# Scattered experts of a mixture layer: the fourth expert's slot numbers and gathers move ahead of the first scatter

**Profiler page.** How to read it: one execution, slowest core, us unless ns; L and a number is a source line. 1 busy time by engine, 2 the same in 40 slices (tenths; PEclk the granted TensorE clock), 3 DMA queues, 4 the chain that set the end, 5 groups by cost and what they waited for, 6 DMA issues and landing times.

```text
span 315.6 us, 5625 instructions
## 1 busy us (share of the span) xinstructions
PE 264.8 (84%) x2026; PEld 167.6 (53%) x2026; DVE 197.7 (63%) x624; ACT 139.2 (44%) x271; POOL 121.8 (39%) x155
## 2 busy tenths in 40 slices
PE   0997886699999999884589999999999999997840
PEld 0656533347888877671124455544444456875630
DVE  2567699837888554465898778765454857562214
ACT  1444342025555565322327767688627323333410
POOL 5867154888554430015121111120010074687740
PEclk9999679855999999987559999999999999999995
DMA  7943668147988889554525533008501011111164
GB/s 195 310 139 127 188 138 163 23 39 85 152 171 167 174 186 176 113 99 123 146 66 137 138 70 70 4 8 296 185 2 33 0 38 27 35 46 48 46 174 133
DMA packets 24079, 35.26 MB, mean 112 GB/s; under 512 B 3452, under 2 KB 15892, under 8 KB 23701
## 3 DMA queue, kind: packets, MB, share of 16 engines
q1 hardware_dynamic: 20595, 29.53, 34.9%
q0 software_dynamic: 2176, 4.26, 10.9%
q10 hardware_dynamic: 1282, 1.12, 1.4%
HBM read 24.09 MB, written 8.52 MB: 103 GB/s over the span
## 4 chain that ended last, share of the span: by engine, by line
PE 52%; DVE 16%; issue 13%; DMA 8%; POOL 6%; ACT 3%; ACTq 0%; SPq 0%; DVEq 0%; POOLq 0%
PE bank L911 47%; DVE score L1857 3%; POOL expert_rows L662 2%; DVE pbuf L1588 2%; POOL xg L609 2%; DMA packc<-in_packc 2%; DMA xg<-normalised,slot_token 1%; PE bank L1241 1%; DMA big<-q_parts 1%; DVE xn L1466 1%; DMA frbuf<-expert_rows 1%; DMA expert_rows<-vaug,srow 1%; POOL rstd L559 1%; DMA q_parts<-parts 1%; PE bank L1364 1%
## 5 line engine op out<-in xcount | busy, mean ns | idle before, releaser
L1857 DVE TENSOR_REDUCE score<-bank 128x2 f32<-128x512 f32 x64 | 41.9, 687 | 12.9 <-PE bank L911 12.1
L609 POOL DMA_INDIRECT xg<-normalised,slot_token x32 | 38.1, 1190 | 24.1 <-PE bank L1057 11.8
L860 ACT ACTIVATE pbuf<-bank 128x512 f32<-128x512 f32 x64 | 37.0, 597 | 15.5 <-PE bank L911 15.2
L559 POOL TENSOR_TENSOR rstd<-veps,mhalf 128x4 f32<-128x4 f32 (+1 forms) x10 | 9.0, 900 | 63.3 <-DVE veps L1458 61.1
L911 PE MATMUL bank<-ks,big 128*128 128x256 bf16 x128 | 28.8, 316 | 5.3 <-DVE score L1857 3.7
L911 PE MATMUL bank<-big,ks 128*128 128x256 bf16 x128 | 24.6, 279 | 0.4 <-ACT pbuf L860 0.4
L662 POOL DMA_INDIRECT expert_rows<-vaug,srow x18 | 18.8, 1047 | 12.1 <-DVE vaug L1821 8.1
L911 PEld LDWEIGHTS bank<-ks,big 128*128 128x128 bf16 x128 | 9.5, 103 | 24.1 <-DVE score L1857 13.8
L624 POOL CAST nmp<-score 128x16 bf16<-128x16 f32 x8 | 1.6, 198 | 48.8 <-DVE score L1857 48.8
L1588 DVE TENSOR_TENSOR pbuf<-rk,iota_s 128x4096 bf16<-128x4096 bf16 (+1 forms) x10 | 18.5, 1855 | 2.7 <-DMA xg<-normalised,slot_token 2.6
L653 POOL DMA_INDIRECT xg<-normalised,sslot x12 | 11.6, 964 | 21.4 <-DVE sslot L1804 18.0
(11 more groups left out here) (235 smaller groups left out, 570.0 us busy)
## 6 DMA issues: line engine op xcount, KB each, us to landing
big<-in_w SPq DMA_DIRECT2D x8, 704.0 KB, 7.5
big<-in_w SPq DMA_DIRECT2D x8, 384.0 KB, 8.8
big<-in_ew SPq DMA_DIRECT2D x12, 256.0 KB, 5.9
ks<-k_parts SPq DMA_DIRECT2D x2, 1024.0 KB, 10.3
big<-ks SPq DMA_DIRECT2D x8, 256.0 KB, 4.9
big<-q_parts SPq DMA_DIRECT2D x8, 256.0 KB, 4.1
k_parts<-parts SPq DMA_DIRECT2D x2, 768.0 KB, 4.6
q_parts<-parts SPq DMA_DIRECT2D x8, 192.0 KB, 2.4
```

The source lines that it names most:

```text
L559: pool.tensor_tensor(out=rstd[:, cs], in0=veps[:, cs], in1=mhalf[:, 0:n], op=ALU.pow).then_inc(ln_rstd, 1)
L609: pool.indirect_dma_start(out=xg[:, g % 2, j, :], out_offset=None, in_=xn_dram, in_offset=bass.IndirectOffsetOnAxis(ap=slot_token[:, g % N ...
L860: a.activation(prob1[:, e % NPROB, :], bank[2 + e % 2][:, :], ACT.Exp).then_inc(a_exp, 1)
L1857: v.tensor_reduce(nm1[:, c, 2 * hp:2 * hp + 2], bank[m % 2][:, :].rearrange("p (h k) -> p h k", h=2), X, ALU.max, negate=True).then_inc(a_ ...
```

**Old kernel.**

| | us |
|---|---|
| median of 3 runs (lowest, highest) | 316.47 (314.93, 317.19) |
| profiled execution, own time | 317.77 |
| its span in the profile | 315.6 |
| TensorE matmul busy | 264.8 (84%) |
| VectorE busy | 197.7 (63%) |
| ScalarE busy | 139.2 (44%) |
| GpSimd busy | 121.8 (39%) |
| 18 scatter issues (L662), busy | 18.8 |
| 12 of the 18 gather issues of the sparse experts (L653, group into xg), busy | 11.6 |

**Reference program.**

```python
capacity = max(1, int(T * CAPACITY_FACTOR / E))
probs_full = jax.nn.softmax(xt @ Wr, axis=-1)
topv, topi = jax.lax.top_k(probs_full, TOPK)
topv = topv / jnp.sum(topv, axis=-1, keepdims=True)
onehot = jax.nn.one_hot(topi, E, dtype=x.dtype)
rank = jnp.cumsum(onehot, axis=0)
keep = (rank <= capacity).astype(x.dtype) * onehot
w = jnp.einsum('tk,tke->te', topv, keep)
h = jax.nn.gelu(jnp.einsum('td,edf->etf', xt, W1) + b1[:, None, :], approximate=False)
y = jnp.einsum('etf,efd->etd', h, W2) + b2[:, None, :]
out = jnp.einsum('te,etd->td', w, y)
```

**Patch.** The fourth sparse expert (number 3) gets its slot numbers and indices at step 81, right after the dense experts' last output matmuls, and its gather is issued with the first three, ahead of the first scatter; GpSimd then alternates a scatter of expert i with a gather of expert i + 4. On TensorE later slot numbers follow an expert's outputs and no longer precede them. On VectorE the one-hots of expert i + 4 come before the bias and the weighted rows of expert i, and its values after them. The buffers and the instructions stay the same; the wait for one-hots has its constant written out.

```diff
-NUMBERS_STEP = {76: 0, 77: 1, 78: 2}
-VALUES_AT = {76: 0, 77: 1, 78: 2}
-AHEAD = 3
+NUMBERS_STEP = {76: 0, 77: 1, 78: 2, 81: 3}
+VALUES_AT = {76: 0, 77: 1, 78: 2, 81: 3}
+AHEAD = 4
@@ sparse_numbers (TensorE)
-                pe.wait_ge(s_oh, AHEAD + i + 1 if i < AHEAD else 2 * (i + 1))
+                pe.wait_ge(s_oh, 3 + i + 1 if i < 3 else 2 * (i + 1))
@@ TensorE, loop over the sparse experts
                 if i + 1 < ES:
                     sparse_transposes(i + 1)
+                sparse_outputs(i)
                 if i + AHEAD < ES:
                     sparse_numbers(i + AHEAD)
-                sparse_outputs(i)
@@ VectorE, loop over the sparse experts
             for i in range(ES):
+                if i + AHEAD < ES:
+                    sparse_onehots(i + AHEAD, 0)
+                    sparse_onehots(i + AHEAD, 1)
                 sparse_bias(i)
+                sparse_weighted(i)
                 if i + AHEAD < ES:
                     sparse_values(i + AHEAD)
-                sparse_weighted(i)
-                if i + AHEAD + 1 < ES:
-                    sparse_onehots(i + AHEAD + 1, 0)
-                    sparse_onehots(i + AHEAD + 1, 1)
```

**Outcome.** Faster: a run takes 0.58% less time than it did.

| | us |
|---|---|
| after, median of 20 runs (lowest, highest) | 315.53 (313.23, 318.48) |
| before, median of 20 runs beside them | 317.3 (314.93, 319.64) |
| ratio after to before, 95% interval | 0.9942 (0.9916 to 0.9968) |
| profiled execution of after, own time and span | 314.05, 311.9 |

The change makes the kernel faster by 0.6%, about 1.8 us. The two profiled spans differ by 3.7 us, and that is more than the change did: 2.04 us of it has passed already at the transposes of the first sparse expert, the last work on TensorE whose predecessors are the same in both kernels (260.15 in the trace before, 258.11 after). So all stage times here count from the start of those transposes, called T.

The account below looks back on a forecast made before the run. TensorE was taken to set the end: first outputs at 267.3, plus 30.2 for five steps and 1.7 for slot numbers, gave 299.2 against 301.06, 1.9 us less; forecast 314.5 us, range 312.8 to 316.3.

Parts of the forecast that it names:

- The waits vanish: TensorE's waits of 1.7 and 1.2 us for gathered rows, whose gathers queue behind scatters on GpSimd, should both vanish.
- Early slot numbers delay the first outputs: On TensorE the fourth expert's slot numbers (0.93 us) come earlier; first expert's outputs some 0.4 us later, near 267.3.
- Slot numbers behind the outputs cost time: On TensorE two slot-number stages of 0.85 us add 1.7 us to five expert steps of 3.03 plus 3.0 us.
- The sum: TensorE's last outputs at 267.3 + 30.2 + 1.7 = 299.2, against 301.06 before: 1.9 us less.
- GpSimd stays ahead of TensorE: GpSimd's first scatter near 270.7, then 21 issues in 27.5 us: ready at 298.2, before the last rows at about 301.1.
- The slower outcome, weighted rows waiting for their buffer because GpSimd falls behind: GpSimd's queue held up 5 us or more, weighted rows wait: about 318 us; slower by over 1% had chance 0.06.
- What follows the last scatter is unchanged: At the kernel's end, after GpSimd's last scatter, nothing was expected to change.

**Why the prediction was right.**

The main cause is the place of one gather in GpSimd's queue. Before, the fourth expert's gather stood behind the first scatter, every later gather behind one more, and TensorE waited 1.71 and 1.20 us for gathered rows of the fifth and sixth expert. With that gather ahead of the first scatter both waits are gone. Shown from both sides: with only GpSimd's order put back, the waits (1.1 and 1.2 us) returned and the kernel took 1.0033 times as long as before the change (0.9998 to 1.0069); with only GpSimd's order changed it took 0.9937 times as long (0.9903 to 0.997), as much gain as the whole change (0.9942). Part of the two waits hung on a single scatter issue, which took 2.06 us where its neighbours took about 1 us, in a queue that had no pause behind it: about 1.05 us of the 2.91, by an estimate from these figures. With the gather moved, the queue has slack for such an issue: with GpSimd's order changed alone one took 1.62 us, and TensorE did not wait.

The forecast was 314.5 us; measured are 315.53. The forecast took 2.0 us off a median of three runs of the kernel before, 316.47 us; over twenty runs that kernel took 317.3, and the change took 1.8 us off it.

Point by point, in times after the start of the first expert's transposes:

- **The waits vanish: right.** The steps from one expert's outputs to the next, which took 7.70 and 7.20 us with a wait in them, take 6.04 us each: 2.82 us less.
- **Early slot numbers delay the first outputs: right, a little undersized.** I forecast 0.4 us; it was 0.68 us (7.40 against 6.72). With slot numbers of 0.93 us ahead of it, which waited 0.16 us for the one-hots, the first hidden layer starts 1.18 us later (2.66 against 1.48); only 0.50 us of that is won back where the slot numbers used to stand, and the first outputs now wait 0.18 us for VectorE's sum.
- **Slot numbers behind the outputs cost time: right.** The sum reckoned 6.03 us for an expert and 0.85 us for slot numbers on top; measured are 6.87 and 6.89 us, where the old order took 6.63 us. In the old order the slot numbers filled TensorE's wait for the gelu; behind the outputs they do not, and 0.20 us of that wait shows ahead of the outputs. Put back alone, the old order of TensorE and VectorE brought the steps to 6.60 and 6.63 us.
- **The sum: right.** -2.82 + 0.68 + 0.24 + 0.26 = -1.64 us at the last outputs; I forecast 1.9 us less. The whole stage became 1.66 us shorter, the timed runs 1.8 us.
- **GpSimd stays ahead of TensorE: right.** Its first scatter starts 1.91 us later than before (I forecast 1.5, from 269.24 to 270.7), and it still waits 1.28 and 2.52 us for the last two experts' rows.
- **The slower outcome, weighted rows waiting for their buffer because GpSimd falls behind: did not come.** Even with the first scatter another 1.7 us later (12.70 us, GpSimd's order changed alone) one weighting waited 3.48 us for a buffer, where the normal wait for outputs is about 3.1 us, and TensorE's last outputs still started 2.8 us earlier than before.
- **What follows the last scatter is unchanged: true here by luck.** The prediction gave no reason for it and left out the loads that run beside the last scatter. From its issue to the end of the span it took 10.07 us before and 10.04 us after. In the two variants that reached the last scatter earlier it took longer: 11.28 us with the old order of TensorE and VectorE put back, 11.78 us with GpSimd's order changed alone. The reason was shown: two loads of 512 KB, which bring scattered rows back and are sent for as soon as the fifth expert's rows have landed, delay the last scatter's landing. With GpSimd's order changed alone, cutting them to 64 KB each brought that landing from 4.37 to 2.27 us after its issue, and the end 2.1 us forward (54.35 to 52.24). In all five kernels with whole loads the last scatter landed 6.3 to 6.5 us after the first of them was sent, whatever the time of its issue, and 0.3 to 0.6 us after the start of VectorE's adds, which wait for those loads. So the sum held because the change moved the fifth expert's end (by 1.94 us) and the last one's (by 1.64 us) nearly together. A bigger gain on TensorE alone was largely taken back in the trace that had one: of 2.8 us that GpSimd's new order alone saved up to the last outputs, 1.1 us reached the end. The timed runs of that variant, 1.0 to 3.1 us faster than before, can't confirm the figure.

The Trainium skill, in "DMA: Bandwidth & Descriptors", section "Issuing engines are not separate DMA queues", says that transfers started by SyncE, ScalarE or GpSimd run on the same 16 DMA engines and interleave. The traces agree that GpSimd's transfers are not apart from SyncE's: the scatter that GpSimd issued took 4.37 us beside SyncE's loads and 2.27 us without most of them. How finely the two take turns no run here shows; with whole loads the scatter landed only after they had.

**What to carry to other kernels.**

When one engine issues loads and stores in one order, look at what stands ahead of each load: a load whose inputs are ready can go into an idle stretch ahead of a store that waits for a whole chain, and every later load moves up with it. Small work that fills an engine's wait (here slot numbers of 0.85 us, which covered some 0.2 us of TensorE's wait for the gelu) is cheapest where it is; moved out, it costs its full length, and the wait shows: 0.24 and 0.26 us more for the two experts. And before a gain in the middle is added to the end, look at what else starts earlier with it: here loads back that meet the last store.

**What the runs showed of the hardware.**

- In these traces an indirect scatter or gather costs GpSimd 0.90 to 1.05 us per issue, but for the long ones below, with 0.30 us between two, and lands about 2.27 us after the issue starts when no large loads run beside it.
- Single issues took 1.6 to 2.4 us (2.06 in the kernel before, 1.61 and 2.42 with TensorE's and VectorE's order put back, 1.62 with GpSimd's order changed alone, 2.23 in the kernel after with its loads back cut). The first and the fourth came again in the same place, 2.07 and 1.62 us, in the same two kernels with their loads back cut, on another chip. Each of them lay beside VectorE's one-hots or, in the last case, its f32 adds; but other issues beside the same instructions took the usual time (1.05 us at 270.43 in the kernel after, under one-hots from 270.13 to 271.95; 0.96 us at 304.33 in the kernel before with its loads back cut, under adds from 303.24 to 305.71). The overlap is seen, and what decides it stays open. The Trainium skill, in "GPSIMD Engine Reference", section "Specifications", has GpSimd share its SBUF interfaces with VectorE and names contention with some VectorE instructions, such as those with two SBUF inputs, which the adds are; that would fit the long issue beside the adds. Whether it is also behind those beside the one-hots, and why other issues stayed short, no run here shows.
